# Flamingo block on one core: the row maxima enter the second attention's scores as a 65th contraction row

**Profiler page.** One profiled execution on the slowest core, in us unless ns is written; L12 is line 12 of the kernel. 1 busy time (PEld: TensorE's weight loads), 2 busy tenths in 40 slices (PEclk: granted clock), 3 DMA queues, 4 the chain that ended last, 5 costly groups with the idle time before them and its releaser, 6 DMA issues. The chain is left out here.

```text
span 518.5 us, 8174 instructions
## 1 busy us (share of the span) xinstructions
PE 434.4 (84%) x2827; PEld 351.1 (68%) x2827; DVE 329.5 (64%) x778; ACT 246.0 (47%) x542; POOL 135.4 (26%) x138
## 2 busy tenths in 40 slices
PE   1677998869699898899888999778894889999796
PEld 0343443537579678797777987677894768778575
DVE  0889277553888449996579966585521347456485
ACT  1122577535368555596463975442450255443122
POOL 4725000003400037000271011450268060003330
PEclk9998999887689999999999999889896889999798
DMA  6994400045000000000000000121222442212120
GB/s 169 315 347 78 59 1 1 0 128 161 0 2 1 2 2 0 1 2 1 2 0 1 2 1 1 62 81 41 62 73 102 133 121 83 82 52 67 60 89 20
DMA packets 27769, 31.19 MB, mean 60 GB/s; under 512 B 5105, under 2 KB 25121, under 8 KB 27473
## 3 DMA queue, kind: packets, MB, share of 16 engines
q1 hardware_dynamic: 23328, 23.92, 14.3%
q0 software_dynamic: 4400, 6.75, 5.8%
HBM read 25.68 MB, written 7.60 MB: 64 GB/s over the span
## 5 line engine op out<-in xcount | busy, mean ns | idle before, releaser
L1650 DVE RECIPROCAL egh<-egh 128x256 bf16<-128x256 bf16 x44 | 76.7, 1742 | 7.4 <-ACT egh L845 7.4
L1288 PE MATMUL bank<-kv,probs 128*128 128x65 f32 x512 | 64.7, 270 | 2.4 <-DVE ctxn L1758 2.3
L1288 PEld LDWEIGHTS bank<-kv,probs 128*128 128x128 f32 x512 | 62.9, 193 | 3.1 <-ACT probs L925 1.7
L925 ACT ACTIVATE probs<-bank 128x512 f32<-128x512 f32 x64 | 37.4, 590 | 26.6 <-PE bank L1271 24.9
L1731 DVE TENSOR_REDUCE negm<-bank 128x2 f32<-128x512 f32 x64 | 41.4, 686 | 3.9 <-PE bank L1245 3.6
L1448 PEld LDWEIGHTS bank<-W,hTs 128*128 128x128 f32 x210 | 30.0, 200 | 19.4 <-DVE hTs L1885 13.3
L1448 PE MATMUL bank<-W,hTs 128*128 128x256 f32 (+1 forms) x210 | 34.5, 303 | 10.2 <-DVE hTs L1885 9.2
L1245 PE MATMUL bank<-Kh,Qs 128*128 128x256 f32 x128 | 32.7, 351 | 11.8 <-DVE negm L1731 5.6
L841 ACT ACTIVATE gu_all<-bank 128x512 bf16<-128x512 f32 x44 | 26.1, 593 | 33.6 <-PE bank L1083 33.5
L1267 PE MATMUL bank<-Qs,Kh 128*128 128x256 f32 x128 | 41.8, 326 | 0.0
L680 POOL TENSOR_TENSOR W<-w_in,W 128x512 fp32r<-128x512 f32 x24 | 30.1, 1291 | 40.6 <-issue 28.1
(11 more groups left out here) (212 smaller groups left out, 963.0 us busy)
## 6 DMA issues: line engine op xcount, KB each, us to landing
xs<-f3A SPq DMA_DIRECT2D x1, 2432.0 KB, 9.8
xin<-xs SPq DMA_DIRECT2D x19, 128.0 KB, 2.1
ys<-y SPq DMA_DIRECT2D x19, 128.0 KB, 2.0
w_q<-in_wq SPq DMA_DIRECT2D x2, 1024.0 KB, 13.6
w_o<-in_woT SPq DMA_DIRECT2D x1, 2048.0 KB, 11.6
w_in<-in_L_ffn_Wg SPq DMA_DIRECT2D x8, 256.0 KB, 3.4
w_in<-in_L_ffn_Wu SPq DMA_DIRECT2D x8, 256.0 KB, 2.7
w_in<-in_L_ffn_Wd SPq DMA_DIRECT2D x8, 256.0 KB, 3.0
```

Source lines behind the costliest of these rows:

```text
L925: done(act.activation(flat(pT[:, n % 3]), bank1(b, FILL_ST + h)[:], ACT.Exp), "p_ready")
L1288: ins = pe.matmul(bank_v(b, h // 2)[:, at:at + DC + 1], pT[:, n % 3, lt, t * P:(t + 1) * P], kv[:, b * T + lt], start=(lt == 0), stop=(lt ...
L1650: done(dve.reciprocal(eg[:, j], eg[:, j]), "e1")
```

**Starting point.**

- time, median of 3 runs: 516.74 us (513.16 to 518.2)
- profiled execution: its own time: 520.34 us
- profiled execution: span: 518.5 us
- busy: PE / DVE / ACT / POOL: 434.4 / 329.5 / 246.0 / 135.4 us
- share of the span: PE / DVE / ACT / POOL: 84% / 64% / 47% / 26%
- granted TensorE clock, mean: 0.931

**Task.**

```python
q_r = jnp.einsum('bshq,hqr->bhsr', q_big, W_qr)
k_r = jnp.einsum('bld,hdr->bhlr', kv_rope, W_kr)
scores = jnp.einsum('bhsr,bhlr->bhsl', q_r, k_r)
attn = jax.nn.softmax(scores, axis=-1)
ctx_c = jnp.einsum('bhsl,bld->bhsd', attn, kv_rope)
ctx_lat = jnp.einsum('bhsd,hkd->bshk', ctx_c, w_kc_kv)
out = ctx_lat.reshape(b, s, H * K) @ Wo.T
...
x = x + jnp.tanh(g_xattn[1]) * _L1_xattn_ref(_layernorm(x, axis=-1), ctx_512, ...)
x = x + jnp.tanh(g_ffn[1]) * _L1_ffn_ref(_layernorm(x, axis=-1), ...)
```

**Modification.**

- The third matmul of each key tile goes. The trailing keys `Kl` keep 64 rows and get a 65th row of ones; the product with `Kl` now takes a new operand `Qm` of 65 rows: the leading queries, and under them the head's row of negated maxima. The small product of trailing keys with trailing queries is left out.
- `Qm` holds 8 heads at a time. It is laid out by DMAs on the chip that ScalarE issues: per batch 8 copies of queries (64 rows of 2 KB) and 16 copies of one row of maxima (1 KB). `Qm` takes the place of `xin` and `xT` of the later stage, so `load_x` also waits for the last scores.
- The maxima are turned in two halves of 8 heads: the first after head 9 of the first scores, the second after head 1 of the second scores.
- `Kl` is written once instead of twice, `ident_r` goes, and a constant of the sort gets a buffer of its own.

```diff
+        Qm = sb("Qm", [P, 8, S], F32R)
+        xin = Qm[:, 0:NXIN].bitcast(F32)
+        xT = Qm[:, NXIN:8].rearrange("p (n a) s -> p n a s", n=2)
...
+        def qm_at(h):
+            return 4 * (h // 4 % 2) + 2 * (h % 2) + h // 2 % 2
+        def max_at(h):
+            return 8 * (h // 8) + qm_at(h)
+        QM_LOADS = 6
+        def qm_loaded(eng, g):
+            eng.wait_ge(ld_qm[g % 2], 16 * QM_LOADS * (g // 2 + 1))
...
# SyncE, load_x
-                    sp.wait_ge(S_["perm_set"], 1)
+                    sp.wait_ge(S_["perm_set"], 2)
                     sp.wait_ge(scattered, 16 * 2 * T * NS)
+                    sp.wait_ge(S_["sT_ready"], NH * B)
...
# ScalarE, attn0
-                done(act.activation(ident_r[:], ident[:], ACT.Copy), "act_const")
-                done(act.activation(negmT[:].rearrange("p (h k) -> p h k", h=2), ident[:, 0:2, None].to_broadcast([P, 2, P]), ACT.Copy),
-                     "act_const")
+                done(act.activation(Kl[DC:DC + 1, :], ident[DC:DC + 1, DC:DC + 1].to_broadcast([1, B * S]), ACT.Copy), "act_const")
...
# ScalarE, attn1
+                def queries_in(n):
+                    if n < 2:
+                        own(act, "q_hi")
+                    for par in range(2):
+                        at = 4 * (n % 2) + 2 * par
+                        act.dma_start(Qm[0:DC, at:at + 2].bitcast(F32), Qs[DC * par:DC * par + DC, par, 2 * n:2 * n + 2].bitcast(F32)).then_inc(ld_qm[n % 2], 16)
+                def copy_max(g):
+                    act.wait_ge(S_["mT_ready"], 2 * b + g + 1)
+                    for n in range(2):
+                        if b or g:
+                            qm_loaded(act, 4 * b + 2 * (g - 1) + n)
+                    done(act.activation(negmT[:], bank[7][0:NP, g * S:(g + 1) * S], ACT.Copy), "mT_sb")
+                def maxima_in(n):
+                    act.wait_ge(S_["mT_sb"], 2 * b + n // 2 + 1)
+                    for k in range(4):
+                        row = 4 * (n % 2) + k
+                        act.dma_start(Qm[DC:DC + 1, row].bitcast(F32), negmT[row:row + 1, :].bitcast(F32)).then_inc(ld_qm[n % 2], 16)
...
-                    yield
-                for _ in range(NP):
-                    yield
-                act.wait_ge(S_["mT_ready"], b + 1)
-                done(act.activation(negmT[0:NH, :], bank[7][0:NH, 0:S], ACT.Copy), "mT_sb")
+                    if n < 2:
+                        queries_in(n)
+                    yield
+                for k in range(NP):
+                    if k == NP // 2:
+                        copy_max(0)
+                        maxima_in(0)
+                        maxima_in(1)
+                    yield
                 yield
...
+                        if h == 1:
+                            copy_max(1)
                         done(act.activation(flat(pT[:, n % 3]), bank1(b, FILL_ST + h)[:], ACT.Exp), "p_ready")
+                        if h in (3, 7):
+                            queries_in(2 + h // 4)
+                            maxima_in(2 + h // 4)
...
# TensorE, attn1
+                def turn_max(g):
+                    pe.wait_ge(S_["m_ready"], NH * b + NP * (g + 1))
+                    if b and g == 0:
+                        pe.wait_ge(S_["ctx_ready"], NP * b)
+                    for t in range(T):
+                        ins = pe.transpose(bank[7][0:NP, g * S + t * P:g * S + (t + 1) * P], negm[:, t, g * NP:(g + 1) * NP], ident[:])
+                    done(ins, "mT_ready")
...
                     done(ins, "s_ready")
+                    if h == NP + 1:
+                        turn_max(0)
...
-                pe.wait_ge(S_["m_ready"], NH * (b + 1))
-                if b:
-                    pe.wait_ge(S_["ctx_ready"], NP * b)
-                for t in range(T):
-                    ins = pe.transpose(bank[7][0:NH, t * P:(t + 1) * P], negm[:, t], ident[:])
-                done(ins, "mT_ready")
                 yield
 
                 def scores_T(h):
...
+                    if h % 4 == 0:
+                        qm_loaded(pe, 4 * b + h // 4)
                     for t in range(T):
                         o = bk[:, t * S:(t + 1) * S]
                         kt = slice(b * S + t * P, b * S + (t + 1) * P)
                         pe.matmul(o, Kh[:, kt], Qs[:, par, pr], start=True, stop=False)
-                        pe.matmul(o, Kl[:, kt], Qs[:, par, pr], start=False, stop=False)
-                        if h == 0 and t == 0:
-                            pe.wait_ge(S_["mT_sb"], b + 1)
-                        ins = pe.matmul(o, ident_r[:, h:h + 1].to_broadcast([P, P]), negmT[:], start=False, stop=True)
+                        ins = pe.matmul(o, Kl[0:DC + 1, kt], Qm[0:DC + 1, qm_at(h)], start=False, stop=True)
                     done(ins, "sT_ready")
...
# values(h)
+                    if h == 0:
+                        pe.wait_ge(S_["mT_sb"], 2 * (b + 1))
...
                         scores_T(h)
+                    if h == 1:
+                        turn_max(1)
...
# VectorE
-                    for lo in (0, DC):
-                        done(dve.tensor_tensor(Kl[lo:lo + DC, n * 512:(n + 1) * 512], bank_k(n)[0:DC, :],
-                                               Kh[0:DC, n * 512:(n + 1) * 512].bitcast(F32), ALU.subtract), "k_split")
+                    done(dve.tensor_tensor(Kl[0:DC, n * 512:(n + 1) * 512], bank_k(n)[0:DC, :],
+                                           Kh[0:DC, n * 512:(n + 1) * 512].bitcast(F32), ALU.subtract), "k_split")
...
-                    done(dve.tensor_reduce(negm[:, :, h], rows(bank1(b, FILL_S + h)), AX.X, ALU.max, negate=True), "m_ready")
+                    done(dve.tensor_reduce(negm[:, :, max_at(h)], rows(bank1(b, FILL_S + h)), AX.X, ALU.max, negate=True), "m_ready")
```

More of the change, by code:

```diff
@@ L187, in flamingo @@
         ident_b = sb("ident_b", [P, P], BF16)
-        ident_r = sb("ident_r", [P, P], F32R)
+        perm_in = sb("perm_in", [P, P])
         neg_half = sb("neg_half", [P, B * T])
@@ L230, in flamingo @@
         negm = sb("negm", [P, T, NH])
-        negmT = sb("negmT", [P, S], F32R)
+        negmT = sb("negmT", [NH // 2, S], F32R)
         f_d = sb("fold_d", [P, T * H])
@@ L288, in flamingo @@
         NXIN = 4
-        xin = sb("xin", [P, NXIN, H])
-        xT = sb("xT", [P, 2, 2, HC * P], F32R)
+        Qm = sb("Qm", [P, 8, S], F32R)
+        xin = Qm[:, 0:NXIN].bitcast(F32)
+        xT = Qm[:, NXIN:8].rearrange("p (n a) s -> p n a s", n=2)
         layer1 = ExitStack()
@@ L382, in flamingo @@
         ld_ga = [sem(f"ld_ga_{n}") for n in range(NGA)]
+        ld_qm = [sem(f"ld_qm_{n}") for n in range(2)]
         zeroed = sem("zeroed")
@@ L587, in _ @@
             sp.wait_ge(S_["m_fold"], NP)
-            load(sp, xin[:, 0].rearrange("p (a s) -> p a s", a=2), d["perm_c"], "sort")
+            load(sp, perm_in[:], d["perm_c"], "sort")
             load(sp, tri[:], d["tri"], "sort")
@@ L765, in _ @@
                     loaded(pool, "sort")
-                    done(pool.tensor_copy(perm_c[:], xin[:, 0].rearrange("p (a s) -> p a s", a=2)), "perm_set")
+                    done(pool.tensor_copy(perm_c[:, 0], perm_in[:]), "perm_set")
+                    done(pool.memset(perm_c[:, 1], 1.0), "perm_set")
                     for e in range(3):
@@ L1102, in ffn0 @@
                 loaded(pe, "wd0")
-                pe.wait_ge(S_["act_const"], 4)
+                pe.wait_ge(S_["act_const"], 3)
                 pe.wait_ge(S_["hsT_sb"], 2 * (b + 1))
@@ L1196, in fold @@
                     elif n == 2:
-                        pe.wait_ge(S_["k_split"], 4)
+                        pe.wait_ge(S_["k_split"], 2)
                     elif n == 3:
@@ L1355, in plan @@
                 bk = bank_head(0)
-                pe.wait_ge(S_["perm_set"], 1)
+                pe.wait_ge(S_["perm_set"], 2)
                 pe.wait_ge(S_["chosen_ready"], NS)
@@ L1727, in attn1 @@
                 if b:
-                    dve.wait_ge(S_["mT_ready"], b)
+                    dve.wait_ge(S_["mT_ready"], 2 * b)
                 for h in range(NH):
                     dve.wait_ge(S_["s_ready"], NH * b + h + 1)
-                    done(dve.tensor_reduce(negm[:, :, h], rows(bank1(b, FILL_S + h)), AX.X, ALU.max, negate=True), "m_ready")
+                    done(dve.tensor_reduce(negm[:, :, max_at(h)], rows(bank1(b, FILL_S + h)), AX.X, ALU.max, negate=True), "m_ready")
                     if h % 2:
@@ L1944 @@
         "first": np.broadcast_to(P * np.stack([np.arange(NE, dtype=np.float32), NE - 1 - np.arange(NE, dtype=np.float32)]), (P, 2, NE)),
-        "perm_c": np.stack([np.triu(np.ones((P, P), np.float32), 1), np.ones((P, P), np.float32)], 1),
+        "perm_c": np.triu(np.ones((P, P), np.float32), 1),
     }
```

**Outcome.** The changed kernel takes 561.6 us (median of 10 runs) against 517.1 us. The mean granted clock of TensorE was between 0.811 and 0.852 in every run of it, against 0.931 in the profile of before.

What follows compares the result with a forecast made beforehand. It took TensorE as nearly full, with VectorE and ScalarE close behind in batches 0 to 2. Gains of 3 us there and about 3 in batch 3, less some scatter, made 5 to 6 off 516.7: 511.5 us, range 504 to 520.

Steps and rivals of the forecast that it cites:

- One matmul in three goes: Per key tile in all four batches: 32 fewer matmuls per batch at 0.12 us, 3.8 us of TensorE each, 15 us in all.
- the wait for the maxima: TensorE's wait for the turned maxima, 1.24 us in batch 1, goes: about 1 us per batch, 4 us more.
- nearly 5: The us per batch that the removed matmuls and the removed wait would save on TensorE if fully realised.
- three engines nearly full: Batches 0 to 2: TensorE, VectorE and ScalarE, coupled through two or three buffers, will not run at TensorE's bound.
- the 1 us per batch counted for it: Gain counted in each of batches 0 to 2, 3 us in all, instead of nearly 5 each.
- The 65-row product lasts as long as the 128-row one: Second scores: the narrower product with the trailing keys should take the same time as the full one.
- ScalarE's issues at 0.4 us, 9.6 us per batch, mostly hidden: 24 DMA issues per batch, in bursts of eight (3.2 us) in the first scores and two of six (2.4 us).
- The forecast's own strongest way to a loss: Bursts not hidden cost 3 us in each of batches 0 to 2, ending near 526 us; slower by over 1%: 0.22.
- Batch 3 keeps 3 us, since the other engines are half idle: Batch 3, only TensorE full: about 3 us of its 5 kept, part taken back by the scatter behind it.
- The copies land before the heads that need them: The layout DMAs' landings, some 2 us, fit ahead of the heads that use them.

**Why the prediction was wrong.**

The forecast was 511.5 us, a gain of 5 to 6 us; the change cost 44.5 us (517.1 to 561.6). The step that failed is that TensorE's durations, read at the full clock, were carried over with no term for the clock, and that the DMA issues on ScalarE were counted as mostly hidden. The main cause of the loss is a pair. The issues hold ScalarE in bursts, so that TensorE waits for it, 0.5 to 0.8 us in batches 0 to 2 and 6.3 us by way of other engines in batch 3; behind these waits TensorE's granted clock fell to its 1.2 GHz level. And with half of the score products filling 65 of the 128 rows, the clock stayed there, though TensorE is shown busy all the time: for some 30 us of the second scores (the ones with the keys on the rows) in batches 0 to 2, until a run of nine products of the experts on 128 rows, and to the end of the attention in batch 3. In batch 1, behind the same waits of 0.77 and 1.00 us, the clock was back within 4 us when the 65 rows were padded to 128 with zeros and ones. Two edits to the changed kernel, alone and together, show the pair:

| | issues on ScalarE | issues on SyncE |
|---|---|---|
| 65 rows | 561.6 us, 1.083 of the kernel before | 530.0 us, 1.020 |
| 128 rows (zeros and ones added) | 541.6 us, 1.040 | 522.3 us, 1.004 |

Taking the issues off ScalarE gave 31.6 us back, filling the rows 20.0 us, and both 39.3 us: less than the sum, because either one alone already prevents part of the long low stretches.

Point by point:

- **One matmul in three goes, 3.8 us of TensorE per batch, and the wait for the maxima, about 1 us.** Right for the matmuls, wrong for the wait. With the issues on SyncE and the clock at 1.00, batches 0 and 1 took 65.0 and 66.7 us against 68.3 before: 3.3 and 1.6 us saved of nearly 5. The wait for the maxima stayed, at 0.75 and 0.99 us where it had been 0.92 and 1.24. And TensorE's wait for VectorE in the experts rose from 0.7 us to 1.2 and 3.0, which bears out that three engines nearly full give only part of the saving back; the 1 us per batch counted for it was exceeded in these two.
- **The 65-row product lasts as long as the 128-row one.** Right for one instruction: 0.28 us each, starting 0.12 us apart, at the full clock. The step that failed is the one behind it: the durations were taken from rows at a clock of 1.00 and carried over as if the clock were given. At the low clock the same instructions start 0.21 us apart, and the product with the values, not touched by the change, went from 64.7 to 100.3 us busy. No term of the sum was for the clock, although the kernel before showed it at 0.50 in several stretches.
- **ScalarE's issues at 0.4 us, 9.6 us per batch, mostly hidden.** Mis-sized, and the hiding failed. Issues in a burst took 0.63 us: eight held ScalarE for 5.04 us, not 3.2, and six for 3.65 us (0.51, 0.62 and 2.52 in the timeline), not 2.4. The forecast's own strongest way to a loss was that the bursts aren't hidden, at 526 us; it had the waits in it, and not the clock. With the issues on SyncE, five plain copies added on ScalarE, 3.27 us with no DMA, cost 7 us per batch on average where TensorE waited 1.64 to 1.66 us: the wait is the smaller part, the clock behind it the larger.
- **Batch 3 keeps 3 us, since the other engines are half idle.** Wrong by some 22 us: its second scores took 55.1 us against 36.4. The eight issues held back a weight split on ScalarE, then on GpSimd, and then the norm of the next stage, for which TensorE waited 6.34 us in program order. An engine at half load isn't free to be held for 5 us when a third engine's work stands behind it. And with no issue left on ScalarE TensorE still waited 2.77 us for that norm, against 1.43 before: VectorE and GpSimd took 3.7 us from the last maximum to it in both kernels, so the time saved on TensorE there became waiting.
- **The copies land before the heads that need them.** Right; no wait of TensorE for them is in the list of waits.

The Trainium skill, "TensorE: Matmul & The Clock Gate", in the section "A second HAM failure mode: psum-queue depth-cycling", says that short idle times between groups of matmuls, when they come often, make the clock swing between its two levels. The trace agrees in part: the clock fell behind a single wait of 1.66 us, and stayed at 1.00 behind another of 2.96 us. The same page of the Trainium skill, in "What's actually happening", has the clock set by how busy TensorE has been. Here TensorE was shown busy in 4.00 of every 4 us for 30 us and the clock stayed at 0.50 with 65 rows, while with 128 rows, behind the same waits, it was back within 4 us in batch 1; where that page of the Trainium skill and this trace differ, the trace decides for this kernel.

What stays open: with full rows and the issues on SyncE, batch 3 still spent some 23 us at the low clock, against about 3 in the kernel before. It wasn't tried whether the missing third matmul, one that filled all rows, or the longer wait ahead of it explains the rest. And no run shows why equal waits drop the clock at one time and not at another: in the kernel before with its trailing-key product cut to 64 rows, waits of 1.05 and 1.04 us at the same place of batches 1 and 2 did so in the first alone.

**What to carry to other kernels.**

When a change takes matmuls away or makes them narrow, read the clock row beside the busy row, and ask at every wait that the change adds on TensorE whether the work behind it will bring the clock back: a wait of some 1.65 us cost 7 us per batch here. Issue many small DMAs from an engine that nothing waits for; at 0.63 us each in a burst, 24 of them per batch on ScalarE were worth 31.6 us of 45. A busy share of 4.00 in 4 us is no proof of speed: count the matmuls in the stretch (21 against 39).

**What the runs showed of the hardware.**

- The same sequence of instructions ran long stretches of second scores at either clock, whichever it had after the first few us. In the kernel before with its trailing-key product cut to 64 rows, batch 1 ran 31 matmuls in 8 us at 0.50 and batch 2 ran 54 in 8 us at 1.00, with TensorE shown busy 8.00 of 8 us in both.
- A product on 64 rows was slower than one on 65 or 128. At the full clock, starts around the 64-row product were 0.2 to 0.3 us apart, its weight load and the next one no longer hidden; around the 65-row and the 128-row product they were 0.12 us apart. That kernel took 631.4 us, 1.211 of the kernel before, although it does less arithmetic.
- Filling rows with zeros in the keys against ones in the operand, which adds nothing to the sums, changed the clock: behind the same two waits in batch 1 it was back within 4 us instead of 30, and the time was 541.6 against 561.6 us.
- With half of the score products on 65 rows, the low clock of batches 0 to 2 ended in or just behind a run of nine products on 128 rows, three times in the changed kernel and three times where ScalarE was held by plain copies.
- Not every wait of TensorE dropped the clock: one of 1.66 us was followed by 20 us at 0.50, one of 2.96 us by none.
